# The order of VectorE's passes at the head of a step, in a fused two-layer attention kernel

## Chip, cores and metric

The kernel runs on one core of one Trainium2 chip. The metric is device time in microseconds of one execution, as a median of several. The engines are called PE (TensorE, matmuls; PEld its weight loads), DVE (VectorE), ACT (ScalarE), POOL (GpSimd) and SP (SyncE, which issues DMAs). Each has its own instruction stream, and semaphores order them.

## The reference, cut to what matters

The input is 32 sequences of 256 tokens of 128 channels, all in float32. Four sub-layers follow one another, each with a residual and a layer norm: an attention with memory keys and top-k, a channel mix, a plain attention with rotary positions, and a routed mixture of 8 experts. The change touches passes of the first and, by their order, of the third. The first attention is (16 heads, 64 memory keys, TOPK = 64):

```python
dots = jnp.einsum('bhid,bhjd->bhij', q, k) * SCALE
dots = jnp.einsum('bhij,hk->bkij', dots, pre_proj)
dots = jnp.where(causal[None, None], mask_value, dots)
kth = jax.lax.top_k(dots, TOPK)[0][..., -1:]
dots = jnp.where(dots < kth, mask_value, dots)
attn = jax.nn.softmax(dots, axis=-1)
attn = jnp.einsum('bhij,hk->bkij', attn, post_proj)
```

The kernel has to find, for each row of scores, the value of rank 64, keep what is at or above it, and take the softmax of the rest.

## The kernel before

A batch is one sequence. It goes through a software pipeline of stages (P, A, F, B, C, M, D: the first attention's projections, the first attention, the channel mix, the plain attention, the router, the experts' matmuls, their end), each one batch behind the one ahead of it, so that one iteration of the outer loop works on several batches at once. An iteration has 8 steps, `n` = 0 to 7. A step handles two heads of the first attention (stage A) and two heads of the plain attention (stage B), and in some steps pieces of the other stages (`batch_work` and the `if n == ...` lines): in step 1 the statistics of the first attention's output and `add_tiles` (L1065, reading the experts' output from PE), in step 3 `shift_logits` (L1101), in step 5 `place_tokens` (L1122), in step 6 `rotate`, in step 7 a sum for the queries (L1213) and `choose_tiles`. Most iterations run in a hardware loop, the first and last are written out.

Each engine has its `step` function, and the order within it is written by hand. There is no planner; an engine works through its own list and waits on semaphores.

For the two heads of step `n` the scores of 256 rows lie in `S[n % 4]`, as `[128, 2 heads, 192 + 320]`: the first 128 rows see 192 keys, the second 320. So an operation over the scores of one head often is a pair, with 192 and with 320 columns. The rank-64 value is found so:

- ACT counts signs twice (L823) and POOL turns the counts into a `threshold` near the wanted value, one step ahead (`first_correction`: L521, L523, L526; `second_correction`).
- DVE's `count_above(n, h)` (L962, two passes for a head) writes into `work` a large negative number where the score is at or above the threshold, and 0 elsewhere; it counts on the side. Its two tensor operands are `S` and a broadcast column `taken`.
- POOL's `below(n, h)` (L481) adds the scores of that head to `work`, one operation of 2 x 512 columns read and 512 written. Now `work` holds the values below the threshold, the others being out of reach.
- DVE's `upper_eight(h)` (L972 maxima, L976 replacing them) and later `lower_eight` (L983) take the 16 largest of each row of `work`; `choose_kth` picks the one whose rank fits.
- POOL's `rank_rows` computes the ranks, and how far a row is out of reach of the 16 (`missed`, L492). PE sums it over the partitions (L1584), and DVE reads the sum (L1016) and would repair.
- DVE's `keep` (L1055) masks the exponentials and sums them, and in the next step POOL's `normalise` (L548, four operations, the first in POOL's step) scales them. PE transposes them (L1404) and multiplies with the values.

Two other passes of DVE have one tensor operand: `maxima(n + 1)` (L1042) takes each row's maximum of the next step's scores, for ACT's exponentials in the next step, and waits for the causal mask that POOL set in the step before. `sum_sizes(n + 2)` (L1035) sums the absolute values of every second score of the step after, for POOL's first guess of the threshold. `max1_of` (L950) takes the maxima of the plain attention's scores straight from PSUM; it opens a step. The first attention of one batch and the plain attention of an earlier batch share each step.

POOL's order in a step: `normalise(n - 1)`, `below(n, 0)`, `first_correction(n + 1)`, `below(n, 1)`, `rank_rows`, then `spread_keys` (L577, in steps 7 and 0), statistics, `mask(n + 2)`, `second_correction(n + 1)`, `first_guess(n + 2)`, and pieces of other stages, among them two indirect DMAs at the end of step 4 (`write_rows`).

PE's order in a step: projections (L1386 to L1391), the piece of another stage, the transposes of the plain attention's probabilities (L1439), the scores of step `n + 3` (L1378), then the sum of `missed` (L1584), the plain attention's scores of the next step (L1369), the transposes of `Pr` (L1404), and the two products with the values (L1452, L1417). PE waits for `missed` in the middle of its list; all that follows in the list waits too.

Of the kernel before, what the change touches and what calls it, by code (L numbers as in the profile page):

```python
# [135 lines left out]
def build(nc, a, nb):  # L136
    region = nb * TOK + P
    tokens_out = a["out"].rearrange("b n c -> (b n) c")
    with ExitStack() as ctx:
# [253 lines left out]
        def live(it, n, d, lag=0):  # L393

            return not isinstance(it, int) or 0 <= it - lag + (n + d) // STEPS < nb

        def psum(use):
            return bank[BANK[use]]
# [511 lines left out]
        def _(dve):  # L910
# [34 lines left out]
            def max1_of():  # L945

                for h in range(2):
                    dve.wait_ge(s1_full, 1)
                    dve.sem_inc(s1_full, -1)  # L949
                    last = dve.tensor_reduce(negmax1[:, h, :], psum(f"s1_{h}")[:, :].rearrange("p (t j) -> p t j", t=T),  # L950
                                             AX.X, ALU.max, negate=True)
                last.then_inc(negmax1_ready, 1)
# [3 lines left out]
            def count_above(n, h):  # L956

                if h == 0:
                    dve.wait_ge(threshold_ready, 1)
                    dve.sem_inc(threshold_ready, -1)  # L960
                for u, _, c0, c1 in units[2 * h:2 * h + 2]:
                    last = dve.scalar_tensor_tensor(out=work[:, h, c0:c1], in0=S[n % AHEAD][:, h, c0:c1], scalar=threshold[:, u:u + 1],  # L962
                                                    in1=taken[:, 0:1].broadcast_to([P, c1 - c0]), op0=ALU.is_ge, op1=ALU.mult,
                                                    accum_out=above[:, u:u + 1])
                last.then_inc(above_ready, 1)

            def upper_eight(h, got):

                dve.wait_ge(below_ready, 1)
                dve.sem_inc(below_ready, -1)  # L970
                for u, _, c0, c1 in units[2 * h:2 * h + 2]:
                    dve.max(window[:, u, 0:8], work[:, h, c0:c1]).then_inc(dve_did, seq.up())  # L972
                    got[u] = seq.n
                for u, _, c0, c1 in units[2 * h:2 * h + 2]:
                    dve.wait_ge(dve_did, got[u])
                    dve.match_replace(work[:, h, c0:c1], window[:, u, 0:8], work[:, h, c0:c1], -BIG).then_inc(dve_did, seq.up())  # L976
                    got[u] = seq.n
# [50 lines left out]
            def scores_copied():  # L1028
                dve.wait_ge(s_copied, 1)
                dve.sem_inc(s_copied, -1)  # L1030
                dve.sem_inc(bank_free[BANK["s_1"]], 1)

            def sum_sizes(m):
                for t, (c0, c1) in enumerate(COLS):
                    last = dve.tensor_reduce(sizes[m % 2][:, :, t], S[m % AHEAD][:, :, c0:c1:SAMPLE], AX.X, ALU.add, apply_absolute_value=True)  # L1035
                last.then_inc(sizes_ready, 1)

            def maxima(m):
                dve.wait_ge(s_masked, 1)
                dve.sem_inc(s_masked, -1)  # L1040
                for t, (c0, c1) in enumerate(COLS):
                    last = dve.tensor_reduce(negmax[m % AHEAD][:, :, t], S[m % AHEAD][:, :, c0:c1], AX.X, ALU.max, negate=True)  # L1042
                last.then_inc(negmax_ready, 1)
# [39 lines left out]
            def flush():  # L1083
                if seq.n:
                    dve.wait_ge(dve_did, seq.n)
                    dve.sem_inc(dve_did, -seq.reset())

            def statistics(src, i):
                for t in range(T):
                    dve.bn_stats(stats[:, i, t, :], src[:, t, :]).then_inc(dve_did, seq.up())  # L1090
                dve.wait_ge(dve_did, seq.n)
                for t in range(T):
                    dve.bn_aggr(mv[:, i, t, :], stats[:, i, t, :]).then_inc(dve_did, seq.up())
# [66 lines left out]
            def end_attention1():  # L1160

                dve.wait_ge(pv_full, 1)
                dve.sem_inc(pv_full, -1)
                dve.reciprocal(rsum1[:, :, :], pv[:, :, :, D1]).then_inc(dve_did, seq.up())
                dve.wait_ge(dve_did, seq.n)
                o1_h = o1[:, :, :].rearrange("p t (h d) -> p t h d", h=H)
                dve.tensor_tensor(o1_h, pv[:, :, :, 0:D1], rsum1[:, :, :].unsqueeze(3).broadcast_to([P, T, H, D1]),
                                  ALU.mult).then_inc(dve_did, seq.up())
# [42 lines left out]
            def turned_part(dst, rows, i):  # L1211

                return dve.tensor_tensor(dst[rows, :], rope[rows, 2 * i, :], rope[rows, 2 * i + 1, :], ALU.add)  # L1213

            def step(it, n, on):
                last_batch = isinstance(it, int) and it == nb + 2
                got = {}
                if live(it, n, 2):
                    scores_copied()
                if "B" in on:  # L1220
                    max1_of()
                if "A" in on:
                    count_above(n, 0)
                    count_above(n, 1)
                if live(it, n, 1):
                    maxima(n + 1)
                if live(it, n, 2):
                    sum_sizes(n + 2)
                if "A" in on:
                    upper_eight(0, got)  # L1230
                given = []
                if n == 0 and "C" in on:
                    end_attention1()
                    given += [pv_free]
                if n == 1 and "F" in on:
                    dve.wait_ge(acc_full, 1)
                    dve.sem_inc(acc_full, -1)
                    statistics(acc, 0)
                if n == 1 and "D" in on:
                    add_tiles(0)  # L1240
                if n == 4 and "F" in on:
                    end_channel_mix()
                if (n == 1 and on & {"F", "C", "D"}) or (n == 4 and "F" in on):
                    dve.wait_ge(dve_did, seq.n)
                    dve.sem_inc(var_ready, 1)
                if n == 5 and "C" in on:
                    place_tokens()
                if n == 6 and "F" in on:
                    rotate()
                    given += [bank_free[BANK["q"]], bank_free[BANK["k"]]]  # L1250
                read_out = seq.n
                if "A" in on:
                    upper_eight(1, got)
                if given:
                    dve.wait_ge(dve_did, read_out)
                    for free in given:
                        dve.sem_inc(free, 1)
                if n == 0 and "C" in on:
                    add_attention1()
                if n == 1 and "F" in on:  # L1260
                    dve.wait_ge(rstd_ready, 1)
                    dve.sem_inc(rstd_ready, -1)
                    for t in range(T):
                        last = dve.tensor_scalar(x1[:, t, :], acc[:, t, :], mv[:, 0, t, 0:1], rstd[:, 0, t:t + 1],
                                                 ALU.subtract, ALU.mult)
                    last.then_inc(x1_ready, 1)
                if n == 2 and "F" in on:
                    mix_tokens()
                if n == 3 and "C" in on:
                    shift_logits()  # L1270
                if n == 3 and "D" in on:
                    finish_tiles()
                if n == 4 and "C" in on:
                    route()
                if n == 6 and "F" in on:
                    turned_part(qT, slice(0, P // 2), 0)
                    turned_part(kT, slice(0, P), 1).then_inc(kT_ready, 1)
                if n == STEPS - 1 and "F" in on:
                    turned_part(qT, slice(P // 2, P), 0).then_inc(kT_ready, 1)
                if n == STEPS - 1 and "C" in on and not last_batch:  # L1280
                    choose_tiles(0)
                if "A" in on:
                    count_missed()
                    counted = seq.n
                    lower_eight(got)
                    repair(n, counted)
                    probs_wanted()
                    dve.wait_ge(dve_did, seq.n)
                    choose_kth()
                    dve.wait_ge(dve_did, seq.n)  # L1290
                    keep(n)
                flush()
# [360 lines left out]
```

## Time and profile before

| | |
|---|---|
| median of 3 runs | 4634.11 us (4628.21 to 4642.57) |
| the profiled execution | 4620.06 us, span 4618.3 us |
| mean granted PE clock | 0.819 of full |
| busy | PE 86%, DVE 84%, PEld 75%, ACT 67%, POOL 55% |
| HBM | 16 GB/s over the span |

A line of the groups names the source line, the engine, the operation, what it writes and reads by the program's names, and shapes; then the count, the busy time, the mean duration and the idle time of the engine before it. A line of the timeline has the start, the length, the engine, the line and the operation, and in brackets the idle time of that engine ahead of it with what ended it (a name with q is the engine's own sequencer, waiting for a semaphore or running what isn't an operation). A `DVE_READ_ACCUMULATOR` of 0.08 us follows each pass that counts on the side. A pass starts some 0.07 us before the one in front of it ends. The steps of one batch that the rows below come from start, by their L950, at 1705.4 (step 2), 1720.4, 1735.0, 1751.1 (step 5), 1765.7 and 1781.1 us (step 7).

### The profile page before, as it was taken

What the parts mean: (1) busy time and instruction counts of PE and PEld (TensorE: products, weight loads), DVE (VectorE), ACT (ScalarE), POOL (GpSimd) and SP (SyncE); (2) the same over time, 40 slices, a digit from 0 to 9 for tenths busy, and PEclk for the clock granted to TensorE, in tenths of its full rate; (3) what the DMA queues carried; (4) which work ended last, traced back from release to release, by engine and by line L of the source; (5) the groups of instructions that cost most, each with busy time, mean ns of one, the idle gap of its engine ahead of it and who ended that gap; (6) DMA issues with size and microseconds to landing.
All of it is one profiled execution on the core that took longest, in us unless ns stands there. A gap on an engine that the chain in (4) does not pass through costs nothing. (4 is left out here: it accounts for less than half of the span.)

```text
span 4618.3 us, 100200 instructions
## 1 busy us (share of the span) xinstructions
PE 3956.3 (86%) x23118; PEld 3441.6 (75%) x23118; DVE 3890.5 (84%) x13316; ACT 3095.9 (67%) x8940; POOL 2541.2 (55%) x5854
## 2 busy tenths in 40 slices
PE   7777989988898888898879888898988889888866
PEld 5456878877787787787768778787877777777755
DVE  2489999899999999999999999999999999999322
ACT  0467777777777777777667777777777777776322
POOL 0266665566656566556556665665566665656222
PEclk9888887788888888888888888888888888887655
DMA  1000000000000000000000000000000000000012
GB/s 35 4 4 4 4 17 5 16 18 16 17 16 18 16 17 6 16 17 16 17 15 17 16 7 16 17 16 17 16 17 17 17 6 16 16 17 15 15 51 90
DMA packets 53745, 80.40 MB, mean 17 GB/s; under 512 B 9308, under 2 KB 40418, under 8 KB 52996
## 3 DMA queue, kind: packets, MB, share of 16 engines
q1 hardware_dynamic: 48132, 64.79, 4.7%
q0 software_dynamic: 4864, 9.00, 0.6%
q14 instruction: 692, 5.67, 0.4%
q8 instruction: 57, 0.93, 0.1%
HBM read 64.78 MB, written 10.10 MB: 16 GB/s over the span
## 5 line engine op out<-in xcount | busy, mean ns | idle before, releaser
L548 POOL TENSOR_SCALAR Pr<-Pr,rsumA 128x192 f32<-128x192 f32 (+1 forms) x1024 | 520.4, 525 | 688.1 <-POOLq L541 685.6
L481 POOL TENSOR_TENSOR work<-work,S 128x512 f32<-128x512 f32 x512 | 656.3, 1282 | 224.7 <-POOLq L520 151.0
L962 DVE SCALAR_TENSOR_TENSOR work<-S,threshold,taken 128x192 f32<-128x192 f32 (+1 forms) x1024 | 738.0, 772 | 7.8 <-DVEq L960 7.8
L1452 PEld LDWEIGHTS pv_bank<-vals,E1T 128*128 128x128 f32 x4096 | 671.4, 256 | 15.5 <-issue 12.8
L1452 PE MATMUL pv_bank<-vals,E1T 128*128 128x9 f32 x4096 | 663.3, 300 | 2.9 <-PEq L1445 1.6
L704 ACT ACTIVATE PT<-bank 128x512 f32<-128x512 f32 x512 | 298.0, 600 | 534.2 <-ACTq L778 532.7
L1417 PE MATMUL acc_bank<-vals,PT 128*128 (+1 forms) x3072 | 576.3, 362 | 0.0
L1417 PEld LDWEIGHTS acc_bank<-vals,PT 128*128 128x128 f32 x3072 | 556.8, 277 | 0.0
L823 ACT ACTIVATE signs<-S,neg_t 128x192 f32<-128x192 f32 (+1 forms) x1024 | 510.9, 526 | 18.8 <-ACTq L819 18.6
L813 ACT ACTIVATE E<-S,neg_top 128x192 f32<-128x192 f32 (+1 forms) x1024 | 435.4, 498 | 107.2 <-ACTq L810 106.5
L823 ACT ACTIVATE signs<-S,fit 128x192 f32<-128x192 f32 (+1 forms) x1024 | 505.4, 500 | 0.7 <-ACTq L819 0.4
L1378 PE MATMUL bank<-keys,xT 128*128 128x192 f32 (+1 forms) x2048 | 491.5, 383 | 11.3 <-PEq L1351 11.2
L950 DVE TENSOR_REDUCE negmax<-bank 128x2 f32<-128x512 f32 x512 | 329.7, 686 | 189.5 <-DVEq L949 189.4
L1369 PE MATMUL bank<-keys,qT 32*128 32x256 f32 x2048 | 348.4, 462 | 161.8 <-PEq L1351 161.6
L1055 DVE SCALAR_TENSOR_TENSOR Pr<-S,kth,E 128x192 f32<-128x192 f32 (+1 forms) x1024 | 439.0, 484 | 9.0
L750 ACT ACTIVATE E<-bank,negmax 128x256 f32<-128x256 f32 x1024 | 395.6, 465 | 71.9 <-ACTq L747 71.4
L1404 PE MATMUL bank<-ident,Pr 128*128 128x128 f32 x2048 | 377.8, 333 | 62.5 <-PEq L1351 60.4
L1404 PEld LDWEIGHTS bank<-ident,Pr 128*128 128x128 f32 x2048 | 277.4, 168 | 186.3 <-issue 185.0
L972 DVE MAX8 window<-work 128x8 f32<-128x192 f32 (+1 forms) x1024 | 380.6, 412 | 36.4 <-DVEq L970 36.2
L976 DVE MATCH_REPLACE8 work<-window,work 128x192 f32<-128x192 f32 (+1 forms) x1024 | 409.4, 406 | 0.0
L1378 PEld LDWEIGHTS bank<-keys,xT 128*128 128x128 f32 x2048 | 343.7, 192 | 59.5 <-issue 20.6
L704 ACT ACTIVATE E1T<-bank 128x512 f32<-128x512 f32 x512 | 284.3, 617 | 134.5 <-ACTq L803 132.7
(223 smaller groups left out, 8380.4 us busy)
## 6 DMA issues: line engine op xcount, KB each, us to landing
wst<-experts_dram SPq DMA_DIRECT2D x70, 578.0 KB, 4.1
vals<-experts_dram SPq DMA_DIRECT2D x10, 578.0 KB, 4.2
xs<-sorted_dram SPq DMA_DIRECT2D x70, 65.0 KB
xload<-L_attn_x_dram SPq DMA_DIRECT2D x32, 128.0 KB, 2.1
xres<-L_attn_x_dram SPq DMA_DIRECT2D x32, 128.0 KB, 2.1
out_dram<-yout,ids_i POOLq DMA_INDIRECT x80, 2.4
sorted_dram<-xrow,slot_i POOLq DMA_INDIRECT x64, 2.4
keys<-sorted_dram SPq DMA_DIRECT2D x10, 65.0 KB, 2.4
```

The source lines that it names most:

```text
L481: pool.tensor_tensor(work[:, h, :], work[:, h, :], S[n % AHEAD][:, h, :], ALU.add).then_inc(below_ready, 1)
L548: last = pool.tensor_scalar(probs, probs, rsumA[m % 2][:, u:u + 1], 1.0, ALU.mult, ALU.mult)
L704: return act.activation(dst, src, ACT.Copy, **kw)
L813: last = act.activation(E[:, h, c0:c1], S[n % AHEAD][:, h, c0:c1], ACT.Exp, bias=negmax[n % AHEAD][:, h, t:t + 1])
L823: last = act.activation(signs[:, h, c0:c1], S[m % AHEAD][:, h, c0:c1], ACT.Sign, bias=neg_t[:, u:u + 1], accum_out=out[:, u:u + 1])
L962: last = dve.scalar_tensor_tensor(out=work[:, h, c0:c1], in0=S[n % AHEAD][:, h, c0:c1], scalar=threshold[:, u:u + 1], in1=taken[:, 0:1].br ...
L976: dve.match_replace(work[:, h, c0:c1], window[:, u, 0:8], work[:, h, c0:c1], -BIG).then_inc(dve_did, seq.up())
L1055: dve.scalar_tensor_tensor(out=Pr[n % 2][:, PROBS[h][u % T]:PROBS[h][u % T] + c1 - c0], in0=S[n % AHEAD][:, h, c0:c1], scalar=kth[:, u:u + ...
L1378: last = pe.matmul(b[:, c0:c1], xT[:, t * P:(t + 1) * P], keys_flat[:, m, KEYS[h][t][0]:KEYS[h][t][1]], start=True, stop=True)
L1404: last = pe.transpose(b[:, j * P:(j + 1) * P], Pr[prev][:, c0:c0 + P], ident[:, :])
L1417: last = pe.matmul(acc[:, t, :], PT[:, i, :], v, start=False, stop=last_of_batch and i in (5, 7), skip_group_check=True)
L1452: last = pe.matmul(pv[:, t, h, :], E1T[i][:, jt, t, :], vals1[:, jt, h, :], start=(jt == 0), stop=(jt == T - 1))
```

## The change

In DVE's `step`, the two `count_above` stood together, followed by `maxima` and `sum_sizes`. Now `sum_sizes` comes first, then the first head's `count_above`, then `maxima`, then the second head's. Nothing else is touched, on no other engine.

```diff
                 if "B" in on:
                     max1_of()
+                if live(it, n, 2):
+                    sum_sizes(n + 2)
                 if "A" in on:
                     count_above(n, 0)
-                    count_above(n, 1)
                 if live(it, n, 1):
                     maxima(n + 1)
-                if live(it, n, 2):
-                    sum_sizes(n + 2)
+                if "A" in on:
+                    count_above(n, 1)
                 if "A" in on:
                     upper_eight(0, got)
```

## Rows read from the trace of the kernel before

**Rows 1.** The page: busy us of each engine, share of the span, instructions.

```profile
PE 3956.3 (86%) x23118; PEld 3441.6 (75%) x23118; DVE 3890.5 (84%) x13316; ACT 3095.9 (67%) x8940; POOL 2541.2 (55%) x5854
```

**Rows 2.** Waits of DVE, 1500 to 3500 us: us in total, times, longest.

```profile
DVE negmax L950 <- DVEq L949: 75.7, 122, 3.4
...
DVE yacc L1065 <- DVEq L1063: 7.7, 10, 0.8
...
DVE lgs L1101 <- DVEq L1100: 5.3, 4, 1.3
DVE spot L1122 <- DVEq L1121: 2.7, 8, 0.4
```

**Rows 3.** Groups of DVE by shape, 1500 to 3500 us: busy us, mean ns.

```profile
L962 DVE SCALAR_TENSOR_TENSOR work<-S,threshold,taken 128x320 f32<-128x320 f32 x244 | 266.6, 1093 | 0.0
...
L1055 DVE SCALAR_TENSOR_TENSOR Pr<-S,kth,E 128x320 f32<-128x320 f32 x244 | 133.3, 546 | 0.0
```

**Rows 4.** Timeline, step 7 of a batch, DVE and GpSimd: start us, us, instruction.

```profile
1781.12 1.29 DVE L950 TENSOR_REDUCE negmax<-bank 128x2 f32<-128x512 f32 x2 [0.26 <-DVEq L949]
...
1781.23 1.95 POOL L548 TENSOR_SCALAR Pr<-Pr,rsumA 128x192 f32<-128x192 f32 x4 [1.31 <-POOLq L541]
...
1782.33 0.45 DVE L962 SCALAR_TENSOR_TENSOR work<-S,threshold,taken 128x192 f32<-128x192 f32 x1
...
1782.71 0.81 DVE L962 SCALAR_TENSOR_TENSOR work<-S,threshold,taken 128x320 f32<-128x320 f32 x1
...
1783.44 0.41 DVE L962 SCALAR_TENSOR_TENSOR work<-S,threshold,taken 128x192 f32<-128x192 f32 x1
1783.70 1.28 POOL L481 TENSOR_TENSOR work<-work,S 128x512 f32<-128x512 f32 x1 [0.53 <-POOLq L520]
...
1783.78 1.55 DVE L962 SCALAR_TENSOR_TENSOR work<-S,threshold,taken 128x320 f32<-128x320 f32 x1
...
1784.95 0.45 POOL L521 TENSOR_TENSOR moved<-fit,signsum 128x4 f32<-128x4 f32 x1
...
1785.27 1.27 DVE L1042 TENSOR_REDUCE neg_top<-S 128x2 f32<-128x384 f32 x2
...
1786.33 1.27 POOL L481 TENSOR_TENSOR work<-work,S 128x512 f32<-128x512 f32 x1 [0.27 <-POOLq L480]
1786.46 0.73 DVE L1035 TENSOR_REDUCE sizes<-S 128x2 f32<-128x192 f32 x2
...
1787.11 0.74 DVE L972 MAX8 window<-work 128x8 f32<-128x192 f32 x2
...
1788.55 0.74 DVE L972 MAX8 window<-work 128x8 f32<-128x192 f32 x2
...
1789.35 1.89 POOL L577 TENSOR_TENSOR keys<-kT,routing 64x1024 f32<-64x1024 f32 x1
...
1790.10 1.43 DVE L1213 TENSOR_TENSOR qT<-rope 64x256 f32<-64x256 f32 x1
```

**Rows 5.** Timeline, step 5 of the same batch.

```profile
1751.07 1.29 DVE L950 TENSOR_REDUCE negmax<-bank 128x2 f32<-128x512 f32 x2 [0.26 <-DVEq L949]
...
1752.94 2.26 POOL L548 TENSOR_SCALAR Pr<-Pr,rsumA 128x192 f32<-128x192 f32 x4
...
1754.32 1.27 DVE L1042 TENSOR_REDUCE neg_top<-S 128x2 f32<-128x384 f32 x2
...
1756.58 0.75 DVE L972 MAX8 window<-work 128x8 f32<-128x192 f32 x2 [0.34 <-DVEq L970]
```

**Rows 6.** Timeline, step 0 of the same batch: GpSimd and PE.

```profile
1674.60 1.28 POOL L481 TENSOR_TENSOR work<-work,S 128x512 f32<-128x512 f32 x1 [3.00 <-POOLq L520]
...
1680.16 0.19 PE L1584 MATMUL bank<-missed,ones 128*1 128x4 f32 x2 [1.62 <-PEq L1351]
...
1681.10 2.06 PE L1369 MATMUL bank<-keys,qT 32*128 32x256 f32 x8 [0.74 <-PEq L1351]
```

**Rows 7.** Stretch in steps 0 and 1: busy us of PE, PEld, DVE, ACT, POOL; PEclk.

```profile
1681.20:1691.30 10.10, 10.10 (x47) 9.40 (x48) 9.58 (x34) 6.19 (x18) 5.59 (x13) 0.50 0.00 1
```

## The prediction

> **What bounds the kernel now.** I read the page first. VectorE (DVE) is busy 84% of the span, TensorE (PE) 86% [rows 1]. So one asks which of the two waits for the other, and the waits of 1500 to 3500 us (122 steps) say it: DVE waits 75.7 us at the head of a step, before the plain attention's scores, which is 0.62 us a step, and at three more places for PE: before `yacc` in 10 of 15 batches (7.7 us), before the logits in 4 (5.3 us), before `spot` in 8 (2.7 us) [rows 2]. DVE sets the pace, and PE is right behind it at those three places.
>
> Then the groups of DVE with shapes kept apart. The threshold pass of 320 columns takes 1093 ns, while `keep`, the same operation on the same shape, takes 546 [rows 3]. The timeline of a step 7 shows why. Times below count from the start of its L950, 1781.12. GpSimd's add L481 runs 2.58 to 3.86; DVE's fourth pass starts at 2.66 and ends at 4.21, which is the add's end plus 0.35. The second pass (0.81) ends 0.34 after L548 does. So a two-operand pass stands still for the whole GpSimd operation and then streams its 320 columns in 0.34 (192: 0.20). It goes both ways: L521, a 4-column operation, lasts 0.45 and ends just behind the fourth pass [rows 4]. One-operand passes pay nothing: L1042 takes 1.27 for its pair here, and 1.27 in a step 5, where L548 runs beside two thirds of it [rows 4, 5].
>
> **The change, part by part.** Nothing is added or removed; no DMA moves, and no wait of DVE changes except that `maxima`'s (mask of the step before, long done) now stands ahead of the second pass. The DVE slots from the starts in [rows 4]: L950 1.21, sizes 0.65, maxima 1.19; an undisturbed pair of passes 0.81: 0.34 from the third pass's start to the fourth's, where it lasts 0.41, and 0.47 for the 0.55 of 320 columns, less the same 0.07 [rows 3, 4]. The sizes and maxima that come earlier or later serve GpSimd's mask and ScalarE's exponentials, which stand behind other work and are not waited for at once; a count by ScalarE needs L523, 0.4 later, and gets it under its own earlier work.
>
> An ordinary step, new order. Sizes 1.21 to 1.86. L548 now ends at 2.06, its last part held by the first pass for about 0.1 (the 0.04 by which that pass is itself over 0.41, and the grant); without it 1.96, as the new first pass begins to stream, so `count_above(n, 0)` costs 0.81 instead of 1.11: 1.86 to 2.67. The add follows the pair's end by 0.26 (2.32 to 2.58 now): 2.93 to 4.21. Maxima 2.67 to 3.86, under the add, free. The third pass asks at 3.86 and waits for the add: 4.41. L521 comes between, then the fourth pass to about 4.85. First maxima of `work` (L972): 4.80 instead of 5.99, **1.19 us earlier**.
>
> The second add is another matter. GpSimd must first do L521, L523, L526. L521 ends near 4.47, L523 is held by the fourth pass to about 4.92, L526 ends at 5.30, and the add follows by 0.27: 5.57 to 6.85, where it is now 5.21 to 6.48. So it is **0.36 later**, although DVE is earlier. Where DVE has nothing between its two `upper_eight`, the second begins 0.14 after the add, at 7.00 instead of 7.43: only 0.43 is kept. And `missed`, which PE waits for, is 0.36 later too.
>
> A late normalisation is the bad case (step 5, two indirect DMAs ahead of it). L548 runs 1.87 to 4.13, the add follows it [rows 5]. Now all four passes are past before the add, and L972 waits for it (1756.58, 5.51 from the step's start). Afterwards L548's last part ends near 4.35, maxima end near 4.15, and the second pair meets the add: the fourth pass ends near 6.0, and L972 comes at 5.95 instead of 5.51, **0.44 later**.
>
> **What the later `missed` does.** In step 0, PE has run out of work and waits 1.62 us for it (L1584). Behind that wait its granted clock is 0.50, the lower of its two levels (1.2 GHz), from 1681.2 to 1691.3 [rows 6, 7]. It is busy from there into step 1, up to the experts' output, for which DVE waits 0.77 us in 10 of 15 batches [rows 2]. In such batches DVE's gain of steps 0 and 1 ends in that wait, and the pair gets longer by the delay of `missed`. In step 0 GpSimd has idled 3.00 us before the first add [rows 6], so L548 is long done, the first pair costs 0.81 already now, and the adds stand 0.30 earlier than in an ordinary step; the delay is there 0.36 + 0.30 = 0.66. The same chain runs from step 2 to the logits of step 3 and from step 4 to `spot` of step 5, there with 0.36.
>
> **The sum for a batch**, shares of batches from [rows 2] (for `yacc` I take 12 of 15, since some of those without a wait must arrive only just behind):
> - steps 0+1: 0.8 x 0.66 longer, 0.2 x (0.89 + 1.19) shorter (0.89 is 1.19 less the 0.30 of step 0): 0.11 longer
> - steps 2+3: 4 of 15 batches 0.36 longer, 11 shorter by 2 x 0.43: 0.53 shorter
> - steps 4+5: 8 of 15 longer by 0.36; the others shorter by 0.2 (of 1.19 - 0.44 = 0.75 the wait for `spot` takes the rest): 0.10 longer
> - step 6: `rotate` stands between the halves, the add is covered: 1.19 shorter
> - step 7: 0.43 shorter
>
> Together 1.94 us shorter; 32 batches: 62 us, 1.3%. The first and last batches, with fewer stages, are taken alike. The profiled execution took 4620.06 (span 4618.3), 14 under the median of 4634.11; the sum makes 4558 of it, and 4572 of the median.
>
> Bounds. L521 may lose against the fourth pass as well: then L523 and L526 follow with nothing hidden, the second add starts near 5.86, 0.65 later. Or L523 slips ahead of the fourth pass: 0.1 later. I take the case between, since in the timeline the two engines alternate one operation at a time [rows 4]. In step 7 L1213, two-operand on 256 columns, takes 1.43, standing behind GpSimd's L577 of 1.89; free it would cost some 0.4 to 0.5, between the 0.41 of 192 columns and the 0.55 of 320 [rows 3, 4]. It would now ask 1.69 after the second add's end (0.14 + 1.55), L577 comes 1.75 after it: a dead heat worth up to 1.0 us, 32 us in all. I leave it out of the sum and keep it in the range.
>
> The Trainium skill, "Advanced Engine Details and Errata", section Mode Summary, says that DVE's two-port mode and GpSimd block each other, and its conditions for the mode (source and destination in SBUF, even sizes) would also fit the maxima. By that the maxima would wait out the add and the change would be worth nothing; the 1.27 of [rows 5] speaks against it. I give that 0.02, within the third rival.
>
> **Rivals.**
> - *PE gives way.* If PE follows DVE at the three places (its low-clock stretches fall elsewhere once steps are shorter), DVE keeps its own path: 0.89 + 1.19 + 0.43 + 0.43 + 0.75 + 1.19 + 0.43 = 5.3 a batch, with step 7's heat 6.3. That is 4430 to 4465; half of it is 4550. For it: in 5 of 15 batches DVE has no wait at `yacc`. Against: the chain begins with GpSimd's add, which gets later. Chance of over 110 us: 0.15.
> - *Slower: GpSimd's small operations lose each turn.* With the second add 0.65 late (0.95 in step 0) and PE at 1.2 GHz behind every longer wait, the three pairs cost 0.95 + 0.65 + 0.65 = 2.25 in every batch, step 6 gives 1.19 and step 7 0.43 + 0.36 - 0.65 = 0.14: 0.92 a batch, 29 us slower, 4663. It decides from a delay d with 3d + 0.30 = 1.19 + (0.79 - d), 0.42 us, if all batches have the three waits. For it: L521's 0.45 [rows 4]. Against: alternation, and the batches whose PE chain isn't late. Chance 0.09.
> - *Nothing.* The maxima are held behind the add as well, at the price of the pass that no longer is (4634), or the three pairs take back their delay in every batch: 0.66 + 0.36 + 0.36 = 1.38 lost, 1.19 + 0.43 = 1.62 won, 8 us: 4626. Chance 0.12.
> - *Forecast*, 20 to 110 us faster: 0.64.
>
> A measurement of this kernel tells 0.3% (14 us). Faster 0.79, same 0.12, slower 0.09. The range goes from 4515, into the first rival and step 7's heat, to 4628, into the last; it leaves out both tails.
>
> **What would show each step.** L962's 320-column mean down from 1093 to about 700, L1042's pair still 1.27; in ordinary steps L481 beginning during L1042, L972 near 4.8, the second L481 near 5.6. In step 5 a fourth pass of over 1.3 us. The wait before `yacc` up from 0.5 to over 2 us in most batches, those before the logits and `spot` up; new waits of some 0.5 us before the second L972 of steps 2, 3 and 7. I am wrong if L1042 gets longer, if the second add isn't later, or if PE's chains don't wait for `missed`.

## The result, and the profile after

The changed kernel takes 4644.13 us (median of 15 runs), the kernel before, on the same chips, 4630.42 (15 runs). The ratio is 1.0029 with a 95% interval of 1.0018 to 1.0041: 0.3% slower, where 1.3% faster was forecast. The time lies above the predicted range. The profiled execution has a span of 4643.0 us, 24.7 more than the one of before.

The page of the changed kernel, busy us by engine. VectorE works 208 us less than in [rows 1], and not one of them is in the time:

```profile
PE 3981.5 (86%) x23118; PEld 3475.1 (75%) x23118; DVE 3682.0 (79%) x13316; ACT 3089.5 (67%) x8940; POOL 2577.0 (56%) x5854
```

The groups of DVE by shape, 1500 to 3500 us (busy us, mean ns):

```profile
L962 DVE SCALAR_TENSOR_TENSOR work<-S,threshold,taken 128x320 f32<-128x320 f32 x241 | 139.9, 580 | 0.0
...
L1042 DVE TENSOR_REDUCE neg_top<-S 128x2 f32<-128x640 f32 x121 | 97.5, 806 | 0.0
L1042 DVE TENSOR_REDUCE neg_top<-S 128x2 f32<-128x384 f32 x121 | 66.0, 546 | 0.0
```

In the kernel before, the two shapes of `maxima` stand so:

```profile
L1042 DVE TENSOR_REDUCE neg_top<-S 128x2 f32<-128x640 f32 x122 | 97.9, 803 | 0.0
L1042 DVE TENSOR_REDUCE neg_top<-S 128x2 f32<-128x384 f32 x122 | 66.1, 542 | 0.0
```

The 320-column pass fell from 1093 ns [rows 3] to 580, nearly to its free length of 546, and `maxima`, which now lies under GpSimd's add, kept its lengths. So the change does what it says. The waits of DVE in the same stretch (us in total, times, longest):

```profile
DVE negmax L950 <- DVEq L949: 76.0, 121, 3.4
DVE yacc L1065 <- DVEq L1063: 59.6, 15, 5.1
DVE window L972 <- DVEq L970: 58.3, 91, 1.3
DVE lgs L1101 <- DVEq L1100: 25.6, 11, 2.4
DVE missed_n L1016 <- DVEq L1015: 14.1, 42, 0.5
...
DVE spot L1122 <- DVEq L1121: 5.9, 12, 1.6
```

Against [rows 2], the head of the step is unchanged, and the waits for PE grew from 7.7 to 59.6 us at `yacc`, in all 15 batches now, from 5.3 to 25.6 before the logits and from 2.7 to 5.9 before `spot`. Two waits that [rows 2] leaves out, in the kernel before:

```profile
DVE window L972 <- DVEq L970: 12.9, 45, 0.4
DVE missed_n L1016 <- DVEq L1015: 12.7, 41, 0.5
```

Per batch (a batch is 129.70 us before and 130.89 after, the mean of 23 batches in the middle of the run, without the one whose step 6 takes 38 to 39 us in both kernels; busy and waiting time of the stretch scaled to that) it adds up: DVE works 6.9 us less, waits 3.0 more for the adds and 4.9 more for PE at those three places, and 0.1 at `missed_n`. That is +1.1 us; measured +1.19.

The table has the mean length of each step over the same 23 batches, from the end of one step's last DVE operation (L1059) to the next one's, worked out from the traces:

| us | steps 0+1 | 2+3 | 4+5 | 6 | 7 | batch |
|---|---|---|---|---|---|---|
| before | 35.69 | 30.21 | 30.48 | 15.37 | 17.95 | 129.70 |
| forecast | +0.11 | -0.53 | +0.10 | -1.19 | -0.43 | -1.94 |
| measured | +1.12 | +0.63 | +0.02 | -1.01 | +0.43 | +1.19 |

The inner batches would make 32 x 1.19 = 38 us of it. The spans differ by 24.7 and the medians by 13.7, so the first and last batches, with fewer stages, lost less or won.

DVE and GpSimd in the timeline of a step 7 of the changed kernel, to be laid beside [rows 4]; it starts at 1785.79:

```profile
1785.79 1.29 DVE L950 TENSOR_REDUCE negmax<-bank 128x2 f32<-128x512 f32 x2 [0.26 <-DVEq L949]
...
1786.31 2.06 POOL L548 TENSOR_SCALAR Pr<-Pr,rsumA 128x192 f32<-128x192 f32 x4
...
1788.64 1.27 DVE L1042 TENSOR_REDUCE neg_top<-S 128x2 f32<-128x384 f32 x2
...
1788.90 1.27 POOL L481 TENSOR_TENSOR work<-work,S 128x512 f32<-128x512 f32 x1 [0.54 <-POOLq L520]
1789.83 0.56 DVE L962 SCALAR_TENSOR_TENSOR work<-S,threshold,taken 128x192 f32<-128x192 f32 x1
1790.13 0.32 POOL L521 TENSOR_TENSOR moved<-fit,signsum 128x4 f32<-128x4 f32 x1
...
1790.53 0.40 POOL L523 TENSOR_TENSOR neg_t<-moved,fit 128x4 f32<-128x4 f32 x1
...
1790.79 0.74 DVE L972 MAX8 window<-work 128x8 f32<-128x192 f32 x2
...
1791.58 1.26 POOL L481 TENSOR_TENSOR work<-work,S 128x512 f32<-128x512 f32 x1 [0.27 <-POOLq L480]
...
1792.99 0.75 DVE L972 MAX8 window<-work 128x8 f32<-128x192 f32 x2 [0.67 <-DVEq L970]
...
1794.55 0.42 DVE L1213 TENSOR_TENSOR qT<-rope 64x256 f32<-64x256 f32 x1
1794.58 2.15 POOL L577 TENSOR_TENSOR keys<-kT,routing 64x1024 f32<-64x1024 f32 x1
1795.00 1.75 DVE L1143 TENSOR_TENSOR backlog<-routing 128x9 f32<-128x9 f32 x1
```

The third pass meets only the tail of the add (0.56), L521 and L523 are each held for a moment, L972 comes 5.00 from the start (4.83 in ordinary steps), the second add 5.79 (5.61). Then L1213 wins its heat against L577 (0.42 instead of 1.43), and the next two-operand pass behind it, of 9 columns, stands 1.75 us. It takes 0.17 to 0.21 where it is free.

PE in steps 0 and 1, one batch of the changed kernel, to be laid beside [rows 6]:

```profile
1684.32 0.19 PE L1585 MATMUL bank<-missed,ones 128*1 128x4 f32 x2 [2.31 <-PEq L1352]
...
1687.77 3.42 PE L1453 MATMUL pv_bank<-vals,E1T 128*128 128x9 f32 x16
...
1700.76 0.61 DVE L1065 SCALAR_TENSOR_TENSOR yacc<-bank,xs 128x128 f32<-128x128 f32 x2 [3.77 <-DVEq L1063]
```

and a stretch of it (busy us of PE, PEld, DVE, ACT, POOL, then PEclk), which is the counterpart of [rows 7]:

```profile
1686.70:1696.80 10.10, 10.10 (x47) 9.83 (x46) 9.61 (x36) 6.47 (x19) 7.36 (x16) 0.50 0.00 1
```

PE waits 2.31 us for `missed` instead of 1.62, and again stands at half clock for some 10 us behind it, all of which it is busy.

### The profile page after: what moved, and what is told of

Its sections match the earlier page's. It is cut to its first block and busy times, and to the rows that moved or that the text cites. A ratio compares the mean times of both kernels' runs of the same rounds, so it can differ in the third digit from the quotient of the medians.

```text
span 4643.0 us, 100200 instructions
## 1 busy us (share of the span) xinstructions
PE 3981.5 (86%) x23118; PEld 3475.1 (75%) x23118; DVE 3682.0 (79%) x13316; ACT 3089.5 (67%) x8940; POOL 2577.0 (56%) x5854
## 5 line engine op out<-in xcount | busy, mean ns | idle before, releaser
L548 POOL TENSOR_SCALAR Pr<-Pr,rsumA 128x192 f32<-128x192 f32 (+1 forms) x1024 | 495.8, 500 | 555.4 <-POOLq L541 551.8
L1453 PEld LDWEIGHTS pv_bank<-vals,E1T 128*128 128x128 f32 x4096 | 691.4, 263 | 14.3 <-issue 10.9
L1453 PE MATMUL pv_bank<-vals,E1T 128*128 128x9 f32 x4096 | 681.3, 304 | 2.7 <-PEq L1597 1.4
L962 DVE SCALAR_TENSOR_TENSOR work<-S,threshold,taken 128x192 f32<-128x192 f32 (+1 forms) x1024 | 521.9, 545 | 0.0
L1379 PE MATMUL bank<-keys,xT 128*128 128x192 f32 (+1 forms) x2048 | 490.0, 382 | 11.4 <-PEq L1352 11.2
L950 DVE TENSOR_REDUCE negmax<-bank 128x2 f32<-128x512 f32 x512 | 329.6, 686 | 189.1 <-DVEq L949 188.9
L972 DVE MAX8 window<-work 128x8 f32<-128x192 f32 (+1 forms) x1024 | 382.9, 414 | 119.1 <-DVEq L970 118.9
L1405 PEld LDWEIGHTS bank<-ident,Pr 128*128 128x128 f32 x2048 | 291.9, 174 | 132.8 <-issue 131.9
```

The costliest lines, as they stand in the source:

```text
L548: last = pool.tensor_scalar(probs, probs, rsumA[m % 2][:, u:u + 1], 1.0, ALU.mult, ALU.mult)
L1379: last = pe.matmul(b[:, c0:c1], xT[:, t * P:(t + 1) * P], keys_flat[:, m, KEYS[h][t][0]:KEYS[h][t][1]], start=True, stop=True)
L1405: last = pe.transpose(b[:, j * P:(j + 1) * P], Pr[prev][:, c0:c0 + P], ident[:, :])
L1453: last = pe.matmul(pv[:, t, h, :], E1T[i][:, jt, t, :], vals1[:, jt, h, :], start=(jt == 0), stop=(jt == T - 1))
```

## The experiments

Two theories at first. **A:** the second add is later, so `missed` is, so PE is, so DVE waits. **B:** what matters is where PE's half-clock stretches lie, and any change of the steps' lengths moves them. **C** came later, about step 7. All ratios are to the kernel before, run beside it, with 95% intervals. The unit by which the waits of PE are read is this: the way from the end of step 7 to DVE's read at `yacc` in step 1 has two parts, T1 up to PE's sum of `missed` in step 0, and T2 from that sum to `yacc` (means of 23 batches, worked out from the traces). T1 is the business of A, T2 of B.

| kernel | time | ratio | `missed` done, step 3 | T1 | T2 | T1+T2 |
|---|---|---|---|---|---|---|
| before | 4630.42 | 1 | 7.72 | 11.10 | 16.03 | 27.1 |
| changed | 4644.13 | 1.0029 | 8.10 | 11.74 | 16.51 | 28.3 |
| sizes first only | 4676.26 | 1.0092 | 8.05 | 11.69 | 16.97 | 28.7 |
| maxima between only | 4606.94 | 0.9940 | 7.76 | 11.11 | 16.56 | 27.7 |
| before, correction last | 4615.47 | 0.9958 | 6.90 | 10.37 | 16.79 | 27.2 |
| changed, correction last | 4577.83 | 0.9877 | 7.59 | 11.19 | 14.43 | 25.6 |
| changed, with fillers | 4636.12 | 1.0019 | | 12.37 | 12.08 | 24.4 |
| maxima between, correction last | 4520.35 | 0.9780 | 7.24 | 10.61 | 15.22 | 25.8 |

(`missed` done: us from that step's L950, in one batch; with the correction last in the changed kernel it is 7.59 in some batches and 7.69 in others. T2 ends where DVE reads. Where DVE waits there, that is the end of PE's list; where it doesn't, it is DVE's own arrival. The kernels ran beside their own runs of before, so they are compared by their ratios.)

**The two halves of the change.** `sum_sizes` alone ahead of the passes (this diff and the next are against the changed kernel):

```diff
                 if live(it, n, 2):
                     sum_sizes(n + 2)
                 if "A" in on:
                     count_above(n, 0)
+                    count_above(n, 1)
                 if live(it, n, 1):
                     maxima(n + 1)
-                if "A" in on:
-                    count_above(n, 1)
```

> Only sum_sizes moved ahead of both threshold pairs; maxima stays behind them. Local expectation of both theories, from the lock of two-operand passes: the fourth pass still meets the first add, first L972 near 5.67 instead of 5.99 from the step's start, second add near 5.54 instead of 5.21 (in step 0 5.54 instead of 4.89). Theory A (PE's chains start from missed, so a later second add lengthens the pairs of steps 0+1 and, where they wait, 2+3 and 4+5): steps 0+1 longer by 0.65, the others at most 0.3 shorter each, in all -5 to +25 us against before. Theory B (what DVE gains shifts PE's low-clock stretches, whatever missed does): little gain, little loss, -15 to +10.

and `maxima` alone between them, `sum_sizes` staying behind the second pair:

```diff
-                if live(it, n, 2):
-                    sum_sizes(n + 2)
                 if "A" in on:
                     count_above(n, 0)
                 if live(it, n, 1):
                     maxima(n + 1)
                 if "A" in on:
                     count_above(n, 1)
+                if live(it, n, 2):
+                    sum_sizes(n + 2)
```

> Only maxima moved between the two pairs; sum_sizes stays behind them. Local: first L972 near 5.1 instead of 5.99, second L972 near 6.65 instead of 7.43, but the second add near 5.2 as before (4.9 in step 0), so missed is not later. Theory A (the lateness of missed cost the gain): steps 0+1 unchanged, 2+3 about 1.2 shorter, step 6 0.9 shorter, step 7 unchanged; 40 to 70 us faster than before. Theory B (shorter DVE steps put PE's chain at the lower clock more often, and DVE waits for it whatever missed does): steps 1 and 3 get the same long waits as in the changed kernel, 0 to 25 us slower than before.

Measured: 1.0092 (1.0076 to 1.0107) and 0.9940 (0.9926 to 0.9955). The sizes alone delay the first add and leave the fourth pass behind it, so `missed` is 0.33 later, and the first L972 only 0.30 earlier. The maxima alone leave `missed` where it was (7.76 against 7.72) and give 0.85 of the 1.19 by which the first L972 can come earlier. The signs are A's, the sizes nobody's: the sizes alone cost 43 us, where A had at most 25 and B at most 10, and the maxima alone give 28, where A had 40 to 70 and B a loss. The waits of this second kernel (DVE, 1500 to 3500 us) don't fit A either:

```profile
DVE lgs L1101 <- DVEq L1100: 33.2, 13, 2.7
DVE yacc L1065 <- DVEq L1063: 27.5, 14, 3.0
DVE window L972 <- DVEq L970: 16.9, 45, 0.6
```

`missed` is not later, and DVE waits for the logits in 13 batches of 15 instead of 4. T1 is that of before, T2 is 0.53 longer. That part is B's.

**GpSimd's small operations moved.** The three of `first_correction` stand between the two adds; here they come behind `rank_rows`, once in the changed kernel, once in the one of before:

```diff
                 if "A" in on:
                     below(n, 0)
-                if live(it, n, 1):
-                    first_correction(n + 1)
-                if "A" in on:
                     below(n, 1)
                     rank_rows()
+                if live(it, n, 1):
+                    first_correction(n + 1)
```

> The changed kernel, with GpSimd's first_correction put behind rank_rows, so that the second add starts as soon as the second pair is done: near 5.05 instead of 5.61, missed 0.55 earlier than in the changed kernel, 0.16 earlier than before. Theory A: the wait of 0.68 before the second L972 nearly gone, the waits at yacc and the logits shorter by 0.55, 60 to 90 us faster than before. Theory B: within 15 us of the changed kernel. ScalarE's second count starts later (near 8.2) in steps 0, 2, 4 and 6; both theories expect nothing of that.

> The kernel before, with first_correction behind rank_rows: second add near 4.4 instead of 5.21, missed 0.8 earlier; DVE's own passes unchanged, except that L521 no longer stands behind the fourth pass. Theory A: PE waits less and DVE's waits at yacc, the logits and spot (1 us a batch) go: 20 to 35 us faster than before. Theory B: within 10 us of before.

Measured 0.9877 (0.9860 to 0.9893) and 0.9958 (0.9944 to 0.9971). In the changed kernel it is worth 1.5%, some 70 us, in the one of before 0.4%, 21 us; both are just under A's ranges (60 to 90, and 20 to 35) or at their edge. In the changed kernel the second add starts at 5.08 instead of 5.61. Waits of DVE in the changed kernel with the correction last:

```profile
DVE yacc L1064 <- DVEq L1062: 15.1, 5, 3.1
DVE lgs L1100 <- DVEq L1099: 11.6, 5, 3.0
DVE rope L1207 <- DVEq L1205: 11.3, 4, 2.8
```

The wait for `yacc` is in 5 batches instead of 15, and when it is there it is still 3 us: a matter of which batches. T1 is 0.55 shorter than in the changed kernel, T2 2.08. In the kernel of before T1 got 0.73 shorter and T2 0.76 longer, so an earlier `missed` alone brought nothing to `yacc`. What `missed` does moves T1; the larger part, T2, isn't given by it.

**PE's sum of `missed` moved** behind the plain attention's scores (L1369) in steps 0, 2, 4 and 6, so that these don't wait for it:

```diff
-                if "A" in on:
+                if "A" in on and n not in LATE:
                     sum_missed()
...
                     scores1((n + 1) % STEPS)
+                if "A" in on and n in LATE:
+                    sum_missed()
```

> The kernel before, with PE's sum of missed (L1584) put behind the plain attention's scores of the next step (L1369) in steps 0, 2, 4 and 6. PE has work while missed is made, so the chain to yacc, the logits and spot no longer starts from missed. Theory A: those waits of DVE (about 1 us a batch) go, 20 to 40 us faster than before. Theory B (low-clock stretches alone, missed only marks the place): PE's idle time moves a place further down, the clock with it; within 10 us of before.

> The changed kernel, with the same edit of PE's list. Everything that DVE gains stays (first L972 at 4.83), the second add is still 0.36 late and the 0.68 before the second L972 stays; only PE's dependence on missed is loosened. Theory A: the 4 us wait at yacc in step 1 shrinks to under 2, steps 0+1 and 2+3 shorter than before; 50 to 100 us faster than the changed kernel, 35 to 85 faster than before. Theory B: within 20 us of the changed kernel.

Measured 1.0002 (0.9988 to 1.0017) and 0.9943 (0.9924 to 0.9962). In the kernel of before there is no gain: T2 (now from a sum that stands later in the list) is 16.86. Waits of DVE there:

```profile
DVE yacc L1066 <- DVEq L1064: 22.5, 15, 1.6
```

three times those of before, though PE no longer stands still for `missed` before those scores. That is B's outcome. In the changed kernel the edit gives 0.9%, some 40 us, between B's 20 and A's 50. Steps 0+1 end 2.17 under those of before, steps 2+3 1.15 under; step 6 is 1.97 longer, with a wait that was not there:

```profile
DVE rope L1209 <- DVEq L1207: 34.7, 11, 4.1
DVE missed_n L1017 <- DVEq L1016: 19.0, 42, 0.9
DVE x2pre L1195 <- DVEq L1193: 15.5, 8, 3.2
DVE yacc L1066 <- DVEq L1064: 8.7, 8, 1.2
```

PE is late at `rotate` instead of at `yacc`. The wait moved.

**Theory C, step 7.** GpSimd's L577 (1.9 us) is met by a two-operand pass in the changed kernel, so: move it off them. Here the correction is last, but in step 7 behind `spread_keys`, which makes L577 early:

```diff
                     rank_rows()
+                if n != STEPS - 1 and live(it, n, 1):
+                    first_correction(n + 1)
                 if n == STEPS - 1 and "F" in on:
                     spread_keys(0)
+                if n == STEPS - 1 and live(it, n, 1):
+                    first_correction(n + 1)
```

> The changed kernel with first_correction behind rank_rows (as in e3), and in step 7 behind spread_keys too, so that L577 there starts 1.2 us earlier than in e3. Theory C (step 7's end follows the end of L577, because a two-operand pass of DVE, L1213 or L1143, stands still until it): step 7 about 0.8 us shorter than in e3 (18.74), near 17.9; 20 to 30 us faster than e3. Without C, as e3.

> e7 with PE's edit of e6. If the three costs (second add late, PE waiting for missed, L577 late) are separate, this has the sum: 100 to 150 us faster than before. If PE's clock takes the gain back elsewhere, it stays near e3, 60 us faster.

Measured 0.9836 (0.9810 to 0.9863): 4546.60 us, by the ratios 0.4% less than with the correction last everywhere, with intervals that overlap by a little. But step 7 takes 18.69, not 17.9 (18.74 with the correction last everywhere), so C's number failed and what gain there is came from elsewhere (a batch takes 127.52 against 127.94). The timeline of a step 7 says why. L577 early:

```profile
1756.32 2.14 POOL L577 TENSOR_TENSOR keys<-kT,routing 64x1024 f32<-64x1024 f32 x1
1756.74 1.75 DVE L1144 TENSOR_TENSOR backlog<-routing 128x9 f32<-128x9 f32 x1
```

and late, in the kernel with the correction last everywhere:

```profile
1765.43 1.89 POOL L577 TENSOR_TENSOR keys<-kT,routing 64x1024 f32<-64x1024 f32 x1
1765.48 0.17 DVE L1151 TENSOR_REDUCE begin<-found 128x2 f32<-128x18 f32 x1
1765.57 1.78 DVE L1152 SCALAR_TENSOR_TENSOR routing<-taken_up,routing 128x8 f32<-128x8 f32 x1
```

A row of short two-operand passes stands in `choose_tiles`, and whichever asks first while L577 runs is held to its end; the one-operand L1151 is not. Moving L577 only changes the victim. With PE's late sum as well: 0.9869 (0.9847 to 0.9891), the median 20 us above the one without, where 100 to 150 us under the kernel before were expected if the gains add. They don't.

**PE kept busy.** Extra matmuls, whose output nothing reads, ahead of PE's wait for `missed` in steps 0, 2 and 4, to see what the half clock costs:

```diff
+FILLERS = {0: 12, 2: 5, 4: 12}
...
+                    b = take_bank("miss")
+                    if n in FILLERS:
+                        for i in range(FILLERS[n]):
+                            pe.matmul(b[:, P:2 * P], ident[:, :], ones[:, :], start=True, stop=True)
                     pe.wait_ge(missed_ready, 1)
```

> The kernel before, with 12, 5 and 12 extra matmuls of PE (128 columns, result not read) ahead of the wait for missed in steps 0, 2 and 4, about 0.14 us each at the upper clock: PE's idle time there is filled, missed is as late as ever. Nothing of the reference is left out. Theory B' (what lengthens the chain is PE's lower clock behind the idle time, not the start of the chain): the chain of step 0 takes about 12 us instead of 16, the waits at yacc and the logits go, 20 to 40 us faster than before. Theory A (the start alone counts): no change, or slower where the extra work overruns.

> The changed kernel with the same extra matmuls. The second add, missed and step 7 stay as they are. Theory B': the waits at yacc (4 us in step 1) and the logits go, steps 0+1 about 3 us shorter than in the changed kernel, 2+3 about 1.2; 80 to 140 us faster than the changed kernel. Theory A: within 15 us of the changed kernel.

> The fastest kernel so far (e7, order of the change and first_correction last) with the same extra matmuls. Theory B': its waits at yacc (2 us a batch) and the logits (0.8) go too, 40 to 80 us faster than e7, near 4480. Theory A: as e7, 4547.

Measured 1.0225 (1.0203 to 1.0247), 1.0019 (1.0005 to 1.0033) and 0.9897 (0.9875 to 0.9918). The fillers cost the kernel before 2.3% and the third one 0.6% (against 0.9836 without them); in the changed kernel they make no difference that a measurement tells (1.0029 without). They took longer than I had sized them. Each is two instructions on PE, so 12 of them are 24 in a row. Here they are in the changed kernel, with PE's sum right behind:

```profile
1686.40 2.84 PE L1587 MATMUL bank<-ones,ident 128*128 128x128 f32 x24
1689.17 0.19 PE L1590 MATMUL bank<-missed,ones 128*1 128x4 f32 x2
```

That is 0.24 us for each, not 0.14, at a granted clock of 1.00 for all of them. They ran past `missed` and delayed its sum (T1 13.77 in the kernel of before with fillers, 11.10 without), and DVE then waits for that sum in the same step; the line below, of the kernel before with fillers, answers to 12.7 us without:

```profile
DVE missed_n L1017 <- DVEq L1016: 51.0, 60, 3.4
```

T2 shows what they were for: in the changed kernel it falls from 16.51 (12.6 to 17.8 over the batches) to 12.08 (11.8 to 12.3), with the same list of matmuls on PE, of which none now runs at half clock; DVE no longer waits at `yacc`. T1 is 0.63 longer, so together they are 3.8 us shorter, and so are steps 0+1. The prediction argued about 0.36. The granted clock over 1500 to 3500 us is 0.87, and 0.83 without fillers. And again the time is given back, DVE's waits in the changed kernel with fillers:

```profile
DVE missed_n L1017 <- DVEq L1016: 33.8, 53, 1.4
DVE rope L1209 <- DVEq L1207: 32.6, 10, 4.3
DVE x2pre L1195 <- DVEq L1193: 16.8, 10, 1.7
```

**PE's list, batch by batch.** The fillers shift more than the clock, but the traces also hold the comparison without them. Take PE's list from its sum of `missed` in step 0 to the last matmul of the experts' output in step 1, for which `yacc` waits; it has the same matmuls in every batch. Three batches of the changed kernel (stretch, length, busy us of PE, PEld, DVE, ACT, POOL, then PEclk, DMA share, GB/s):

```profile
1168.09:1179.52 11.43, 10.67 (x82) 9.46 (x83) 10.91 (x41) 7.17 (x20) 8.34 (x18) 1.00 0.00 1
1684.32:1700.61 16.29, 15.58 (x82) 14.18 (x83) 12.12 (x47) 7.50 (x20) 10.20 (x22) 0.69 0.00 1
2079.00:2096.56 17.56, 16.81 (x82) 14.97 (x83) 12.13 (x47) 7.38 (x20) 10.22 (x22) 0.61 0.00 0
```

In the first two PE has waited 2.23 and 2.31 us for `missed`, which is as late in the one as in the other. In the first no half clock follows: DVE doesn't wait at `yacc`, and steps 0+1 take 32.9 us, less than in the kernel before. In the second 10.2 us are at half clock: DVE waits 3.77, and the steps take 36.7. The sixteen matmuls of L1453 take 1.85 us in the one and 3.42 in the other. Counted over the 23 batches, worked out from the traces:

| half clock in the list, us | list, us | before | changed |
|---|---|---|---|
| none | 11.4 to 11.9 | 5 | 1 |
| 6.8 | 15.5 | 2 | 0 |
| 10.2 | 16.1 to 16.3 | 16 | 17 |
| 13.5 to 13.7 | 17.4 to 17.7 | 0 | 5 |

DVE waits at `yacc` in exactly the batches of the last two rows. The list from step 2 to the logits shows the same in these two kernels and in the one with the maxima alone: with at most 3.4 us of half clock in it DVE doesn't wait, with 6.8 or more it does, and that is in 6 of 23 batches before, 17 in the changed kernel and 21 with the maxima alone, where `missed` is on time. So the half clock sizes T2. What decides whether it comes is not the length of PE's wait alone: 2.23 us above without it, and 0.45 us with 10.2 us of it in a batch of the maxima-only kernel.

**The best of both.** The maxima between the pairs, the sizes left behind them, and the correction moved as in C:

```diff
-                if live(it, n, 2):
-                    sum_sizes(n + 2)
                 if "A" in on:
                     count_above(n, 0)
                 if live(it, n, 1):
                     maxima(n + 1)
                 if "A" in on:
                     count_above(n, 1)
+                if live(it, n, 2):
+                    sum_sizes(n + 2)
```

> e7 with sum_sizes back behind the second pair (as in e2). Second add near 4.7 instead of 5.08, and DVE reaches the second L972 near 6.55 with the add done: missed another 0.4 earlier. Theory A: 10 to 30 us faster than e7. If the clock decides, within 15 us of e7 or slower, since e2 had the largest share of low clock.

Measured 4520.35 us, 0.9780 (0.9757 to 0.9802): 2.2% faster than the kernel before, the fastest of all, and by the ratios 26 us under the one with the correction moved, within A's 10 to 30. `missed` is 0.48 earlier than before and 0.86 earlier than in the changed kernel; a batch takes 126.87. Waits of DVE:

```profile
DVE yacc L1066 <- DVEq L1064: 21.6, 11, 2.4
DVE window L973 <- DVEq L971: 18.0, 47, 1.1
DVE rope L1209 <- DVEq L1207: 16.8, 8, 2.1
```

Waits for PE are still 2.4 us a batch (`yacc` and `rope`); DVE's gain is now larger than what they take. This run doesn't tell A from B: `missed` is earlier, and PE's list to the logits has no half clock in any of the 23 batches (6.8 us or more in 6 of them with the sizes first).

## Why the prediction was wrong

**The lock, and the order in an ordinary step: right.** A two-operand pass stands for a whole GpSimd operation, and the one-operand passes `maxima` and L972 keep their lengths. The 320-column mean went to 580, below the 700 forecast. First L972 4.83 in an ordinary step (4.80 forecast), second add 5.61 (5.57), second L972 7.02 (7.00). This is the rule of the Trainium skill, "SBUF — State Buffer", section "SBUF: two separate sides": the port pair is locked for the whole instruction by whichever starts first, and only those DVE passes with two SBUF inputs (or in a two-port mode) are concerned. The rows agree, down to 9 columns that take 1.75 us; the 806 and 546 of L1042 beside the add speak against so wide a reading of the Trainium skill, "Advanced Engine Details and Errata", section Mode Summary, as the one to which I had given 0.02. Step 5 was mis-sized: the normalisation starts at 2.31, not 1.87, and the first add at 4.63, so the fourth pass takes 0.81 only, not over 1.3, and L972 comes at 6.28, not 5.95.

**The second add's delay: right where it was forecast.** 0.40 in ordinary steps (0.36), 0.71 in step 0 (0.66), 0.30 in step 2 (0.36). T1 grew by 0.64.

**Steps 0+1, the step that failed first.** The prediction kept the share of batches in which PE holds DVE, 12 of 15, and the length of PE's list as they were before the change. The share was good for the kernel before, where 18 of 23 lists have 6.8 us of half clock or more. In the changed kernel all 15 are held, and T2 is not a constant. T1+T2 grew by 0.64 + 0.48 = 1.12, which is the whole of the +1.12 of steps 0+1. With the 0.66 in every batch the term would have been +0.66. The other 0.48 is the half clock: the batches without it went from 5 of 23 to 1, and 5 now have 13.5 us or more. In a batch with 10.2 us of it the list is as long as before (16.3).

**Steps 2+3: the shares of batches were taken from [rows 2] and held constant.** Forecast 4 of 15 with a wait before the logits, measured 11; +0.63 instead of -0.53. Within a kind of batch the forecast was fair: the mean of those that are held rose by 0.23 (0.36 forecast), that of those that are free fell by 0.82 (0.86). But 17 of 23 are held and not 6, and this isn't the delay of `missed` (the maxima alone have none, and 21 of 23 are held); it is how many lists have the half clock in them. DVE, which arrives earlier, then waits 2.2 us instead of 1.3. This was in the text as a rival's condition ("its low-clock stretches fall elsewhere once steps are shorter"), with the sign taken as a gain only.

**Steps 4+5 and 6.** -1.01 against -1.19 in step 6 is right but for one batch with 4.1 us of waiting at `rotate`. That steps 4+5 came out at +0.02 (+0.10 forecast) is in part luck: step 4 got 0.99 shorter and step 5 1.00 longer, and in step 5 L972 comes 0.76 later, not 0.44.

**Step 7: the second term that failed**, +0.43 instead of -0.43. I had kept it as a dead heat between L1213 and L577, worth up to 1.0 us to the good. L1213 did win. I did not ask what stands behind it: L1143, held 1.75 us in every batch instead of 0.2. And the normalisation ahead of step 7, behind two indirect DMAs of GpSimd at the end of step 6 (L619), now starts 0.52 from the step's start instead of 0.11 and pushes the first add, so that the second L972 comes 0.29 later than in an ordinary step. The sum is -0.43 - 1.0 + 1.55 + 0.29 = +0.4.

**The waits at L950.** The 75.7 us of [rows 2] are not 0.62 us in each step: 107 of them are 0.26 to 0.27 and 15, one in each batch, 3.1 to 3.4, and the scores that L950 reads had been done by PE for over 2.5 us each time. They are the same in both kernels (76.0), so no term hangs on them.

**The rivals.** The time lies between "Nothing" (4634) and the "slower" rival (4663), and by the mechanism of neither: the second add was 0.4 late, not 0.65, and the three pairs lost 1.77 us a batch and not 1.38, while step 7 won nothing. The rest of the loss is T2 and its like before the logits, and the one rival about PE's stretches had them change to the good only. **Open:** which batches get the half-clock stretches. The runs show that they move with every reordering and what each costs; they don't show a rule by which one would have predicted 22 of 23 batches and not 18. Nor is it settled where the 0.4% of the correction behind `spread_keys` come from.

## What to carry to other kernels

A lock between two engines works both ways: what one gains by asking at another time, the other's next small operations can lose. So ask at once which operation of the other engine is next and who waits for it. Here the maxima alone gave 0.6%, and 2.2% once GpSimd's small operations had also left the path of `missed`. When two engines are nearly level, the number of batches in which one waits for the other is a result of the step lengths and not a constant of the profile: recompute it, with the other engine's list at its short and at its long duration (here 11.4 and 16.3 us). A pass that wins a race leaves the race to the next one in line, so go through the list behind it.

## What the runs showed of the hardware

- A two-operand pass of 9 columns, 0.17 to 0.21 us free, took 1.75 us behind GpSimd's L577, and one of 8 columns 1.78: the price of the lock is what is left of the other operation, and not one's own length.
- As fillers, 24 matmul instructions of 128 columns took 2.84 us at a granted clock of 1.00, and the profile gives each as 275 ns, since they overlap. They start 0.11 us apart. A mean duration doesn't tell the clock.
- The same list of PE's matmuls took 11.4 us at a granted clock of 1.00, 16.3 at a mean of 0.69 and 17.6 at 0.61, in three batches of one execution.
- PE waited 2.2 to 2.3 us ahead of both the first and the second of these lists, and the half clock came in one only.
- The granted clock of 1500 to 3500 us was 0.83 in the kernel before and in the changed one, and 0.87 in the changed one with fillers, where the time was no better (4636.12).
